# 34 bf16 products with no reader in TensorE's drain order of a conditioned attention and adapter kernel

**Profiler page.** The page is one execution under the profiler, slowest core; times in us unless marked ns, Lnnn a source line. Parts: engine busy times, 40 slices in busy tenths (PEclk is TensorE's granted clock), DMA queues, the critical chain, the costliest instruction groups (busy, mean ns, idle before and its releaser), DMA issues.

```text
span 300.3 us, 6069 instructions
## 1 busy us (share of the span) xinstructions
PE 249.0 (83%) x1928; PEld 175.2 (58%) x1928; DVE 257.3 (86%) x1195; ACT 145.7 (49%) x286; POOL 28.7 (10%) x40
## 2 busy tenths in 40 slices
PE   0450977898899989998999899989998999899950
PEld 0340644576567756675767576757665776565720
DVE  4592799499999999999999999999999899574556
ACT  3400445274555555645655465546564536655050
POOL 2000110030011001100110011002000000200032
PEclk9999999799999999999999999999999999999575
DMA  5969978967993897389649945994697000000012
GB/s 141 334 186 226 301 223 199 341 204 206 271 329 117 178 331 221 106 197 337 197 132 229 336 136 141 210 347 137 195 260 231 1 2 0 3 1 0 2 52 87
DMA packets 55603, 53.70 MB, mean 179 GB/s; under 512 B 4546, under 2 KB 53987, under 8 KB 54564
## 3 DMA queue, kind: packets, MB, share of 16 engines
q1 hardware_dynamic: 54956, 52.53, 61.9%
q10 hardware_dynamic: 616, 0.79, 1.0%
HBM read 45.97 MB, written 7.34 MB: 177 GB/s over the span
## 4 chain that ended last, share of the span: by engine, by line
DVE 63%; PE 17%; DMA 10%; issue 6%; SPq 2%; ACT 1%; ACTq 0%; POOL 0%; DVEq 0%
DVE F L662 24%; DVE F L674 18%; DMA qstack<-qparts_dram 5%; PE bank L851 4%; DMA x_sb<-in_x 3%; PE bank L1040 3%; DVE u L754 2%; DVE u L741 2%; DMA qparts_dram<-parts 2%; PE bank L983 2%; PE bank L973 2%; DVE nt L209 1%; PE bank L889 1%; PE bank L920 1%; DVE z L733 1%
## 5 line engine op out<-in xcount | busy, mean ns | idle before, releaser
L438 ACT ACTIVATE PT<-bank 128x512 f32<-128x512 f32 x128 | 75.6, 598 | 79.7 <-PE bank L851 79.7
L662 DVE CUSTOM_DVE_ANT_0 F<-bank,F 128x256 f32<-128x256 f32 x256 | 97.2, 415 | 13.0 <-PE bank L892 13.0
L674 DVE TENSOR_SCALAR F<-F,mx 128x256 f32<-128x256 f32 x256 | 85.4, 377 | 0.0
L851 PE MATMUL bank<-idf,F 128*128 128x128 f32 x512 | 77.5, 274 | 0.3 <-ACT PT L438 0.2
L889 PE MATMUL bank<-maskb,idb 128*128 128x512 bf16 x128 | 50.1, 392 | 20.6 <-DMA qstack<-qparts_dram 10.9
L851 PEld LDWEIGHTS bank<-idf,F 128*128 128x128 f32 x512 | 60.4, 141 | 3.1 <-DVE F L674 0.9
L892 PE MATMUL bank<-kstack,qstack 72*128 72x256 bf16 x256 | 50.3, 278 | 0.0
L892 PEld LDWEIGHTS bank<-kstack,qstack 72*128 72x128 bf16 x256 | 25.6, 100 | 18.3 <-issue 1.4
L920 PE MATMUL bank<-PT,vaug 128*32 128x256 f32 x512 | 34.3, 385 | 0.0
L889 PEld LDWEIGHTS bank<-maskb,idb 128*128 128x128 bf16 x128 | 12.6, 98 | 36.7 <-issue 19.1
L662 DVE DVE_READ_ACCUMULATOR2_ANT mx<- 128x1 f32 x256 | 20.4, 80 | 0.0
(11 more groups left out here) (116 smaller groups left out, 299.6 us busy)
## 6 DMA issues: line engine op xcount, KB each, us to landing
F<-in_fside SPq DMA_DIRECT2D x32, 1024.0 KB, 12.6
kparts_dram<-parts SPq DMA_DIRECT2D x24, 192.0 KB, 2.4
kstack<-kparts_dram SPq DMA_DIRECT2D x7, 576.0 KB
qstack<-qparts_dram SPq DMA_DIRECT2D x21, 192.0 KB
qparts_dram<-parts SPq DMA_DIRECT2D x7, 192.0 KB, 2.8
x_sb<-in_x SPq DMA_DIRECT2D x8, 128.0 KB, 6.1
out<-x_sb SPq DMA_DIRECT2D x3, 256.0 KB, 2.3
mask_sb<-in_mask SPq DMA_DIRECT2D x8, 64.0 KB, 9.8
```

The source lines that it names most:

```text
L438: nc.scalar.activation(PT[:, k % NPT, :, :], ZB[k % 2][:, :].rearrange("p (t q) -> p t q", t=QT), ACT.Exp).then_inc(sm["probs_ready"], 1)
L662: last = nc.vector.tensor_tensor_reduce(out=F[:, r, h % G, t, :], in0=SB[h % 2][:, t * S:(t + 1) * S], in1=F[:, r, h % G, t, :], scale=1.0 ...
L674: last = nc.vector.tensor_scalar(z, z, mx[:, n % 2, t, h:h + 1], None, ALU.subtract)
L851: return mm(dst, src, idf[:, :], start=start, stop=stop, is_transpose=True)
```

**Starting point.**

| what | value |
|---|---|
| median of 3 runs | 304.12 us (301.9 to 310.0) |
| the profiled execution, its own time | 302.5 us |
| its span | 300.3 us |
| TensorE matmul busy | 249.0 us (83%) |
| VectorE busy | 257.3 us (86%) |
| ScalarE busy | 145.7 us (49%) |
| mean granted TensorE clock | 0.965 of full |
| chain that ended last | VectorE 63%, TensorE 17%, DMA 10%, issue 6% |

**Computes.**

```python
x = _ln(src) * (1.0 + scale) + shift                      # scale, shift from silu(sin_emb(timestep)) @ W_ada
scores = einsum('bhqd,bhkd->bhqk', q / sqrt(8), k) + attention_bias
probs = softmax(where(src_mask, -inf, scores), axis=-1)
x = x + (einsum('bhqk,bhkd->bhqd', probs, v) @ Wo + bo)
h = _ln(x) * g2 + beta2
x = x + _gelu2(h @ W1 + b1) @ W2 + b2
# second layer, every item with the matrix of its domain
hidden = gelu(x @ down_W.T + down_b)                       # 32 wide
hidden = (hidden @ expert_W[idx].T + expert_b[idx]) + domain_emb[idx]
y = hidden @ up_W.T + up_b + x
out = (y - mean(y)) * rsqrt(var(y) + eps) * ln_gamma + ln_beta
```

**Change tried.** A function `keep_busy` issues bf16 products: the identity (128 or 64 of its columns) times the 512 columns of an old mask tile, started and stopped in one instruction, into a PSUM bank that no engine reads at that time (bank `MA`, or the partitions 64 to 127 of the bank `EB`, whose partitions 0 to 31 the adapter uses). Its waits are for semaphore values that were reached earlier. It is called 14 times with 34 products in all, between the steps of TensorE's drain. Nothing else is changed.

```diff
+            def keep_busy(bank, p0, times):
+
+                if bank is MA:
+                    pe.wait_ge(sm["hid_ready"], B - 2)
+                else:
+                    pe.wait_ge(sm["probs_ready"], H * B)
+                for i in range(times):
+                    mm(bank[p0:P, :], idb[:, p0:P], maskb[:, 0, :, :].rearrange("p t s -> p (t s)"),
+                       start=True, stop=True)
+
             y2, z = B - 2, B - 1
-            drain = {(B, 3): [(turn_z2, y2)],
-                     (B, 5): [(ff1, y2, 0), (turn_ctx, z), (ff1, y2, 1), (turn_ctxn, z), (expert, 0),
-                              (out_project, z), (up_project, 0), (expert, 1), (ff2, y2), (up_project, 1),
+            drain = {(B, 0): [(keep_busy, MA, 0, 2)],
+                     (B, 1): [(keep_busy, MA, 0, 2)],
+                     (B, 2): [(keep_busy, MA, 0, 2)],
+                     (B, 3): [(turn_z2, y2), (keep_busy, MA, 0, 3)],
+                     (B, 5): [(ff1, y2, 0), (turn_ctx, z), (ff1, y2, 1), (keep_busy, MA, 0, 1), (turn_ctxn, z),
+                              (expert, 0), (keep_busy, EB, 64, 2),
+                              (out_project, z), (keep_busy, EB, 64, 2), (up_project, 0), (expert, 1), (ff2, y2),
+                              (keep_busy, EB, 64, 2), (up_project, 1), (keep_busy, EB, 64, 3),
                               (turn_z2, z), (expert, 2), (down_project, y2), (ff1, z, 0), (ff1, z, 1),
-                              (expert, 3), (up_project, 2), (up_project, 3), (ff2, z), (down_project, z),
-                              (expert, 4), (up_project, 4)]}
+                              (keep_busy, EB, 64, 2), (expert, 3), (up_project, 2), (up_project, 3),
+                              (keep_busy, EB, 64, 2), (ff2, z), (keep_busy, EB, 64, 3), (down_project, z),
+                              (keep_busy, EB, 64, 5), (expert, 4), (keep_busy, EB, 64, 3), (up_project, 4)]}
```

**Forecast.** The prediction took TensorE itself to bound the drain from about 262 to 286 us. A cost of 3.7 us less a gain of 3.9 us gave -0.2 us, so 303.9 us, within 301.2 to 308.0 us.

**Effect.** The edit cost 3.0% of the run time.

| | before | after |
|---|---|---|
| median of 4 runs | 305.8 us (301.9 to 310.0) | 312.31 us (310.75 to 313.52) |
| the profiled execution, its own time | 302.5 us | 313.45 us |
| its span | 300.3 us | 311.5 us |
| TensorE matmul busy | 249.0 us | 257.4 us |
| mean granted TensorE clock | 0.965 | 0.961 |

The ratio is 1.030, with a 95% interval of 1.018 to 1.042: slower, clear of noise, and whether by more than 2% stays open. The medians of all executions in the table are 2.1% apart. The time lies outside the forecast range of 301.2 to 308.0 us.

A forecast was written before the change was run, and what follows sets the result against it.

The forecast's parts named there:

- What bounds the drain: From about 262 to 286 us TensorE itself was said to bound the drain, busy all of the time.
- 3.9 us if the bf16 products hold the clock: Gain in the drain at full clock: 2.9 us from the stretch 279.3 to 285.9 us, 1.0 us after 290 us.
- the likeliest case: The bf16 products hold TensorE's clock in the drain, so gain and cost nearly cancel at 303.9 us; within 2%, chance 0.91.
- The warning sign: In the drain the clock fell to half at about 279.3 us although TensorE showed no idle time before.
- the rival: The clock falls at 279 us whatever the products do: about 308.5 us; slower by over 2% was given 0.06.
- 16 x 0.23 = 3.7 us: Cost on the drain's chain: 16 of 34 products stand where TensorE has no wait, 0.23 us each.
- The other 18: The products that fall into TensorE's waits, claimed to cost close to nothing.
- The base: The trace of the kernel before: half clock from 279.3 to 285.9 us and after 290 us, which priced the gain.
- The strongest way to slower: Clock falls at 279 us regardless, 3.7 us stay, slow-stretch products take twice as long: about 308.5 us; over 2% slower 0.06.

**Why the prediction was wrong.**

The forecast was 303.9 us, gain and cost nearly cancelling; measured were 312.31 us, a ratio of 1.030 (1.018 to 1.042), and 309.19 us, a ratio of 1.011 (1.0025 to 1.0196), when the changed kernel was run again in a later batch. The main cause is that about half of the added products stand where TensorE has no wait, on the chain that ends last: they take 5.0 us of it in the trace, and the granted clock gives nothing dependable in return. In the kernel with those 16 products alone they took 4.7 us of the chain, and the ratio was 1.022 (1.005 to 1.038); since the base of that ratio was two low executions, and the unchanged kernel run beside it came out at 1.012, the ratio by itself shows little (the medians of those two kernels, 309.52 and 306.74 us, are 0.9% apart). Plainer is the comparison at equal clock, that is, of the mean span with a line through the unchanged kernel's spans against their mean clocks: the 16 products are 4.6 us above that line, and the changed kernel is 7.3 us and 5.4 us above it in its two batches. Its own mean clock (0.959 and 0.965) was about the unchanged kernel's 0.957.

- *What bounds the drain.* The reading that TensorE itself bounds it was right: in every trace the chain runs through its instructions, one behind the other, from the adapter's first product to the last second feed-forward product (with the 18 products alone it leaves TensorE just ahead of that one, at 287.0 us).
- *The step that failed: "3.9 us if the bf16 products hold the clock", taken as the likeliest case.* They did not hold it. In the first trace of the changed kernel the clock fell from 2.4 to 1.2 GHz at about 273 us, again at 280 and 294 us, and the half clock cost 6.0 us there and 5.5 us in a second trace. The warning sign had been named, that the clock fell behind a TensorE without idle time; it was given to the rival and not to the likeliest case. With 32 products in the places of the 16 the clock did hold in the one trace, and the half clock cost 0.3 us; but then the products took 7.6 us, the ratio was 1.026 (1.013 to 1.039), and the kernel stood 8.2 us above the unchanged one at equal clock. So even where the clock held it did not pay.
- *The cost, 16 x 0.23 = 3.7 us, was mis-sized.* The count of 16 was right. Three full-width products took 0.65 us, 0.22 us each; the 64-column ones took 0.55 us for two, 0.98 us for four and 1.41 us for six, so about 0.215 us each and 0.12 us once for each of their six calls, which the sum had left out: at full clock the 16 come to 4.2 us. In the first trace of the changed kernel three of them ran at half the clock and took 1.42 us, so the sum was 4.8 us, with 0.2 us more behind the last feed-forward product.
- *The other 18 cost close to nothing.* None of their time shows on the chain but those 0.2 us; alone they gave a ratio of 1.017 with an interval of 0.984 to 1.050, which neither supports nor denies it, and 1.5 us at equal clock, of which the trace assigns 0.2 us to them.
- *The base.* The one trace of before had lost 3.8 us to the half clock in the drain. The same kernel, unchanged, lost 9.7 us in its next trace, and its 18 executions in the later batches range from 298.5 to 310.4 us of span, going with the mean clock at 2.07 us for 0.01 (2.6 us with the longest ones counted). A range of 6.8 us around a sum of terms from one such trace was too narrow. Of the 11.2 us between the first trace of each kernel 3.3 us arose ahead of the turn of item 6's norm (260.8 against 257.5 us), where only six of the products stand, and did not come back in the repeat (256.0 us for the same event). So part of the measured 1.030 is chance.
- *The strongest way to slower,* the clock falling whatever the products do, at 308.5 us, was the mechanism that came true. It fell short by the dearer products, by the base, and because the clock fell sooner and more often than in the trace it was priced from.

On the clock and idleness: in the unchanged kernel's second trace TensorE shows 5.00 us busy of 5.00 us in each of the five stretches from 265 to 290 us, and the clock was 0.50 in three of them. Over all eight traces the falls ahead of TensorE's last work come within the up projections or up to 1.7 us behind them (these are products of 33 rows, 0.41 us, and float32 transposes, 0.26 us, in turn); the clock rises within the long 128-row products or up to 2 us behind them. The Trainium skill, "TensorE: Matmul & The Clock Gate", Part 4 on PE-mode transposes, says that a transpose does not count as busy time for the clock as a matmul does. The place of the falls agrees with that. But with 32 more transposes in the drain the clock fell only once ahead of TensorE's last work, and the half clock cost 1.3 us in that trace, so that rule alone does not foretell it here. Where a fall comes for identical code differs from execution to execution (264.6 us and 279.3 us in the two traces of the unchanged kernel), and what decides it is not shown by these runs. Nor is it settled whether the 16 bf16 products moved the mean clock at all. With 32 of them it was 0.966 to 0.980 in four executions, which only one of 18 of the unchanged kernel reached, so these very likely did.

**What to carry to other kernels.**

A product with no reader is free only where its engine waits for something that ends last; on an engine that the chain runs through it costs its full length, here 0.22 to 0.28 us each, and about 0.5 us at half the clock. Before spending such products on the clock, price the clock from several executions of the unchanged kernel, span against mean granted clock, since one trace can be off by 6 us in the very stretch in question. And compare the gain at its best with the cost of the amount that was seen to hold the clock (here 32 products, 7.6 us, against at most 3.9 us of gain in the first trace), not with the amount that one would like to spend.

**What the runs showed that was not expected.**

The fully busy engine with a halved clock is one such thing, told above. The other is a collision between VectorE and GpSimd at the end. With only the 18 products in waits, the last second feed-forward product took 1.89 us, VectorE's beta pass over six tiles (line 810, which applies the last norm's factor and offset) then ran beside GpSimd's two passes over other tiles of the output (line 348 multiplies by gamma, line 351 adds beta), and took 4.75 us in place of 1.66 us. The rows are VectorE's pass in that kernel, and then GpSimd's:

```profile
292.01 4.75 DVE L810 SCALAR_TENSOR_TENSOR x_sb<-x_sb,nt,rows_sb 128x128 f32<-128x128 f32 x6
296.68 0.48 DVE L774 BATCH_NORM_STATS2 st<-bank 128x6 f32<-128x128 f32 x2
```

```profile
292.74 1.26 POOL L348 TENSOR_TENSOR x_sb<-x_sb,rows_sb 128x512 f32<-128x512 f32 x1 [30.89 <-ACT x_sb L504]
294.08 1.26 POOL L351 TENSOR_TENSOR x_sb<-x_sb,rows_sb 128x512 f32<-128x512 f32 x1
295.30 1.31 POOL L348 TENSOR_TENSOR x_sb<-x_sb,rows_sb 128x512 f32<-128x512 f32 x1
```

In the unchanged kernel's first trace the same pass had ended by 289.1 us, ahead of GpSimd's first pass at 289.9 us. VectorE's pass kept the last norm's statistics waiting until 296.7 us, although the last up projection had ended at about 294.4 us. Not all of these 2.2 us were lost: of the first four small instructions (128x2) of the norm that follows, one or two took over 1.1 us each in every other trace, where GpSimd was still at work; here the longest took 0.56 us. In all, 9.1 us passed from the end of the last up projection to the end of the execution, against 7.7 us in the first trace of the unchanged kernel and 8.0 to 8.9 us in the other traces. The Trainium skill, "SBUF — State Buffer", section "Who interferes with whom", says that a VectorE instruction with two inputs in SBUF contends with a GpSimd instruction that reads SBUF. The beta pass's single tiles of up to 1.42 us beside GpSimd's passes of 1.26 us, where an undisturbed tile took 0.34 us, agree with that. No run took GpSimd's work away, so the collision is read from the traces and not shown by an experiment.
